# A gated-linear-attention and mixture-of-experts layer on one core: a reordered start, an earlier weight copy, and a last stage that adds on GpSimd and reads PSUM

## The chip, the cores and the metric

The kernel runs on one core of a Trainium2 chip. The metric is device time in microseconds; the time before is 534.63 us, the median of three runs.

## The reference, cut to what matters

```python
x = inputs                                   # 32 sequences of 256 tokens, 128 features, float32
q, k, v = heads(x @ Wq), heads(x @ Wk * SCALE), heads(x @ Wv)       # 16 heads, 4 and 8 wide
g = exp(log_sigmoid(x @ Wg1 @ Wg2) / 16)                            # decay
state_t = state_{t-1} * g_t + k_t v_t ;  o_t = q_t . state_t        # a scan over time
o = silu(x @ Wg + bg) * normalise_per_head(o) @ Wo
x = layernorm(x + o)
logits = x @ gate_w.T ; two best of 8 experts, softmax over the two
y = sum over the two of weight * (silu(x @ w1[e]) @ w2[e])
out = layernorm(x + y)
```

## The kernel before

Nothing is scheduled by a tool: each engine has its own hand-written program, and semaphores tie them together. The 8192 tokens go through three stages.

**The attention units.** There are 16 units of 512 tokens. For each unit TensorE (`values`, `keys`, `decays`, `queries`, `gate_inputs`, all through `project`, L736) makes five projections; ScalarE copies values and keys out of PSUM (`copy_v` L535, `copy_k` L529) and computes the softplus of the decay (L509, L516, L523); VectorE forms the log sigmoid (`log_sigmoid_d`, L968); ScalarE takes its exponential (`decay_exp`, L544). The values go to memory and come back spread over partitions in four groups (`spread_values`: L364 writes, L368 reads one transfer for each group). VectorE multiplies each group by the keys (`keys_values`, L976), scans it (`scan`, L984) and multiplies by the queries (`product`, L994). All units but the first and the last few run in loops whose body is software-pipelined over three units. Ahead of the first unit stands a set-up: the decay weights Wg1 Wg2 are multiplied on TensorE (L828, L831) and copied to `wx` on VectorE (L962), and VectorE also folds the centring into the router's weights (L1084), converts small tables (L1088 to L1093) and copies `wo_wogw` (L1095), all before the first L968. SyncE issues the loads of units 2 and 3 before it waits for the values of unit 1.

GpSimd scatters each token's row to its two experts' regions in memory (`scatter`, L470).

**The expert tiles.** There are 56 tiles of 256 rows and then 23 of 128. For tile k TensorE transposes the rows of tile k+1 (`turn_rows`, L732), makes `hidden` of tile k (L883, L879 in the short tiles) and `outputs` of tile k-1 (L898). VectorE splits rows and first-layer weights into two parts of reduced precision (`split_rows` L1180 and L1182, `copy_weights` L1165 and L1167), works out each row's weight and destination (`fields`, L1346 to L1355), and between them computes the table of the later tiles in 18 pieces (`late_table`). `table_sb` counts its finished parts; L1252 writes the one that makes it 4, for which TensorE waits before `turn_rows` of tile 4. ScalarE applies silu (L662), weighs the outputs (`weigh`, L675) and makes the leading part of the rows (`lead_rows`, L693). GpSimd sends the rows back to memory (L488).

**The last stage.** The 64 blocks of 128 tokens are handled in 16 groups of four. SyncE loads the two experts' rows of a group into `y0` and `y1` (L432), eight groups ahead. For all groups but the first TensorE adds the two by two matmuls with the identity into PSUM (`add_up`, L947 and L948). VectorE adds the residual row `yres` (L1380; for group 0 L1375 and L1377), takes four `bn_stats` (L1389) and four `bn_aggr` (L1398), and `final_shift` (L1406). ScalarE takes the root (L571, L573) and applies scale and shift to three of the four blocks (`final_apply`, L719), reading and writing `yres`; GpSimd applies them to the fourth (L497). SyncE stores the group (L439), and only after that store is issued does it issue the load of the group nine later. The ScalarE program goes `final_root(s)`, `final_apply(s - 1)`; the VectorE program `final_add(s)`, `final_stats(s - 1)`, `final_shift(s - 2)`, `final_aggr(s - 1)`.

## Time and profile before

| | us |
|---|---|
| median of three runs | 534.63 (533.94 to 538.74) |
| profiled execution, its own time | 532.11 |
| its span | 530.3 |
| TensorE busy | 465.2 (88%) |
| VectorE busy | 400.7 (76%) |
| ScalarE busy | 362.0 (68%) |
| GpSimd busy | 296.9 (56%) |

Engines run side by side, so busy shares do not add up to the span, and each is a mean over the three stages. What a change in one stage is worth is read from the stage's own timeline: which engine works without a gap there, and which wait ends last. The profiled execution takes 1.8 us more than its span, outside of what the trace shows.

### The profile page before, as it was taken

To read this page: it belongs to the slowest core of one execution; us is meant where nothing else is said; L and a number is where in the kernel's file an instruction comes from. 1 tells how busy PE (TensorE), PEld (TensorE's weight loads), DVE (VectorE), ACT (ScalarE), POOL (GpSimd) and SP (SyncE) were. 2 spreads that over 40 slices of the span, in tenths; PEclk is the share of its full clock that TensorE was granted. 3 is DMA by queue.
4 is the path that set the end of the run, shared out by engine and by line. 5 is a ranking of instruction groups with operands and counts; after the bars stand their busy time and mean duration, and the time that the engine had idled before them with its cause. 6 is when DMAs were issued, how large, how long until landed. Compare 5 with 4: busy or idle time off the path is not lost. (4 is left out here: it accounts for less than half of the span.)

```text
span 530.3 us, 13020 instructions
## 1 busy us (share of the span) xinstructions
PE 465.2 (88%) x2860; PEld 343.3 (65%) x2861; DVE 400.7 (76%) x1311; ACT 362.0 (68%) x957; POOL 296.9 (56%) x289
## 2 busy tenths in 40 slices
PE   5798888888888887759999999999999999992991
PEld 2244444444444443459999999999999999891430
DVE  0999999999999999977777666666666555551795
ACT  3688888888888888564666555665566656452487
POOL 0004777777777777767755565555655564442121
PEclk9999999999999999898999999999999999997897
DMA  5455656666445444133432222222222222114895
GB/s 200 158 159 185 199 199 201 201 199 199 160 160 166 162 142 131 51 93 117 122 100 73 79 76 81 73 72 80 75 69 77 77 67 64 47 56 144 283 369 160
DMA packets 53848, 70.60 MB, mean 133 GB/s; under 512 B 8346, under 2 KB 32029, under 8 KB 53808
## 3 DMA queue, kind: packets, MB, share of 16 engines
q1 hardware_dynamic: 45392, 53.17, 32.2%
q0 software_dynamic: 8416, 16.99, 9.8%
q8 instruction: 13, 0.21, 0.2%
q14 instruction: 27, 0.22, 0.2%
HBM read 43.56 MB, written 27.03 MB: 133 GB/s over the span
## 5 line engine op out<-in xcount | busy, mean ns | idle before, releaser
L470 POOL DMA_INDIRECT expert_rows<-yres,slot x128 | 151.5, 1183 | 94.5 <-issue 80.8
L488 POOL DMA_INDIRECT expert_out<-yo,fdst x135 | 137.2, 1017 | 97.5 <-ACT yo L675 70.1
L898 PE MATMUL ps<-w2s,kv 128*128 x1080 | 136.0, 278 | 0.2
L898 PEld LDWEIGHTS ps<-w2s,kv 128*128 128x128 f32 x1080 | 128.7, 193 | 1.6 <-issue 0.3
L675 ACT ACTIVATE yo<-ps,fw 128x128 f32<-128x128 f32 x135 | 43.4, 364 | 85.1 <-PE ps L898 38.0
L883 PE MATMUL ps<-xb,state_r 128*128 128x256 f32 x672 | 93.5, 289 | 4.4 <-issue 3.5
L662 ACT ACTIVATE kv<-ps 128x512 f32<-128x512 f32 (+1 forms) x158 | 84.7, 538 | 13.9 <-PE ps L879 4.3
L883 PEld LDWEIGHTS ps<-xb,state_r 128*128 128x128 f32 x672 | 83.2, 189 | 6.8 <-issue 4.6
L736 PE MATMUL ps<-xs,wx 128*128 128x512 f32 x160 | 78.7, 607 | 5.5 <-DMA wx<-projections 4.1
L984 DVE TENSOR_TENSOR_SCAN state<-dec,kv 128x512 f32<-128x512 f32 x64 | 74.7, 1207 | 0.0
L772 PE MATMUL ps<-state,others_c 128*128 128x512 f32 x128 | 66.1, 622 | 5.3 <-DVE state L994 3.7
L736 PEld LDWEIGHTS ps<-xs,wx 128*128 128x128 f32 x160 | 30.4, 193 | 43.1 <-issue 35.8
L1182 DVE TENSOR_TENSOR xb<-ps,xb 128x256 fp32r<-128x256 f32 x56 | 23.8, 425 | 30.6 <-ACT xb L693 27.9
L772 PEld LDWEIGHTS ps<-state,others_c 128*128 128x128 f32 x128 | 21.2, 192 | 37.2 <-DVE state L994 28.0
L1165 DVE CAST state_r<-w1s 128x512 fp32r x56 | 26.2, 468 | 23.3 <-PE ps L883 20.6
L994 DVE TENSOR_TENSOR state<-qs,state 128x512 f32<-128x512 f32 x64 | 41.9, 677 | 0.2 <-issue 0.2
L976 DVE TENSOR_TENSOR kv<-kv,ks 128x512 f32<-128x512 f32 x64 | 41.9, 682 | 0.0
L1167 DVE TENSOR_TENSOR state_r<-w1s,state_r 128x512 fp32r<-128x512 f32 x56 | 39.3, 702 | 1.9
L796 PE MATMUL ps<-wo_wogw,go 128*128 128x136 f32 x128 | 20.0, 301 | 23.5 <-DVE go L1007 20.4
L796 PEld LDWEIGHTS ps<-wo_wogw,go 128*128 128x128 f32 x128 | 16.7, 198 | 27.3 <-DVE go L1007 23.4
L732 PE MATMUL ps<-setup_c,xl 128*128 128x128 f32 x135 | 27.6, 274 | 0.1
L497 POOL TENSOR_SCALAR yres<-yres,crs,csh 128x128 f32<-128x128 f32 x16 | 7.2, 450 | 36.6 <-DVE csh L1406 36.6
(136 smaller groups left out, 675.2 us busy)
## 6 DMA issues: line engine op xcount, KB each, us to landing
kv<-values SPq DMA_DIRECT2D x64, 256.0 KB, 3.4
xl<-expert_rows SPq DMA_DIRECT2D x56, 131.0 KB, 2.1
xs<-x SPq DMA_DIRECT2D x16, 256.0 KB, 4.6
values<-vs SPq DMA_DIRECT2D x16, 256.0 KB, 2.0
state<-expert_out SPq DMA_DIRECT2D x16, 256.0 KB, 4.6
w1s<-expert_out SPq DMA_DIRECT2D x16, 256.0 KB, 5.1
out<-yres SPq DMA_DIRECT2D x16, 256.0 KB, 3.3
expert_out<-yo,fdst POOLq DMA_INDIRECT x135
```

Source lines behind the costliest of these rows:

```text
L470: pool.indirect_dma_start(out=rows, out_offset=bass.IndirectOffsetOnAxis(ap=slot[:, s % 2, m:m + 1], axis=0), in_=yres[:, s * TL + t, :], ...
L488: pool.indirect_dma_start(out=ybuf, out_offset=bass.IndirectOffsetOnAxis(ap=fdst[:, s.of(RB), t:t + 1], axis=0), in_=yo[:, s.of(RB), t, :] ...
L662: nc.scalar.activation(hb[:, s.par, 2 * b:2 * b + 2, 0:n], ps[:, 2 * s.par + b, :].rearrange("p (f t) -> p f t", f=2)[:, :, 0:n], ACT.Silu ...
L675: nc.scalar.activation(yo[:, s.of(RB), t, :], ps[:, 5 + s.par, t * D:(t + 1) * D], ACT.Copy, scale=fw[:, s.of(RB), t:t + 1]).then_inc(yo_s ...
L736: nc.tensor.matmul(bank, wx[:, w, :], xs[:, s.of(XB)], start=True, stop=True).then_inc(done, 1)
L772: mm = nc.tensor.matmul(obank, cen[:, g, :], state[:, s.par, g], start=(g == 0), stop=(g == G - 1))
L883: mm = nc.tensor.matmul(ps[:, 2 * s.par + f // 2, (f % 2) * TS:(f % 2 + 1) * TS], wb1[:, s.par, a, f * P:(f + 1) * P], xb[:, s.par, b, :], ...
L898: mm = nc.tensor.matmul(ps[:, 5 + s.par, t * P:(t + 1) * P], hb[:, s.par, f, t * P:(t + 1) * P], w2s[:, bass.ds(e, 1), f, :].rearrange("p ...
L976: v.tensor_tensor(kv[:, s.par, g], kv[:, s.par, g], ks[:, s.par], ALU.mult).then_inc(kv_sb, 1)
L984: v.tensor_tensor_scan(state[:, s.par, g], dec[:, s.par], kv[:, s.par, g], 0.0, ALU.mult, ALU.add).then_inc(scan_sb, 1)
L994: v.tensor_tensor(state[:, s.par, g], qs[:, s.par], state[:, s.par, g], ALU.mult).then_inc(qst_sb, 1)
L1167: v.tensor_tensor(wb1[:, s.par, 1, :], whole, wb1[:, s.par, 0, :].bitcast(F32), ALU.subtract).then_inc(bw_sb, 1)
```

## The change

It has three parts. (1) The start. TensorE runs seven matmuls on a tile of zeros (`blank`, in `go`) before its first data arrives. The first unit's order becomes values, set-up of the decay, decay, keys, queries; on ScalarE the softplus and the decay's exponential stand around `copy_k`; on VectorE the router's two operations move behind the scans, and the four groups go multiply, scan, multiply, scan, one by one. SyncE spreads the values of unit 1 before it loads units 2 and 3. (2) The expert tiles. VectorE copies the weights of tile 2 before the last unit's slots, and in each later tile before it splits the rows; the pieces of the later table come one tile later; TensorE makes the outputs of tile 1 before the hidden layer of tile 2; ScalarE does silu of tile 1 before the leading rows of tile 2. (3) The last stage. For groups 1 to 14 GpSimd adds `yres` to `y0` in memory of the core, TensorE adds that to `y1` in PSUM, and `bn_stats` and all four applications read PSUM; the VectorE addition and GpSimd's application are gone. Groups 0 and 15 are added on VectorE; group 15 is applied by ScalarE (two blocks) and VectorE (two). Group 0 is added and its statistics taken before group 1. Eight matmuls whose result is not used stand before the first `add_up`.

```diff
@@ scalar, start
-            for stage in (copy_v, copy_k, softplus_in, softplus_exp, softplus_ln, copy_q):
+            for stage in (copy_v, softplus_in, softplus_exp, softplus_ln, copy_k, decay_exp, copy_q):
@@ sync, start
             spread_values(Step(0, 0, XB), 0)
+            spread_values(Step(0, 1, XB), 1)
             for k in range(2, XB):
                 load_x(Step(0, k, XB), k)
@@ tensor, start
+            pe.wait_ge(setup_dve, 1)
+            for _ in range(7):
+                nc.tensor.matmul(ps[:, 7, :], blank[:, 0:P], blank[:, 0:UNIT], start=True, stop=True)
+            pe.wait_ge(proj_in, 16)
             values(Step(0, 0, XB), 0)
             pe.wait_ge(setup_in, 32)
             nc.tensor.transpose(tbank[0:16, 0:P], wg1, idn).then_inc(wg1t_ps, 1)
-            keys(Step(0, 0, XB), 0)
...
-            for stage in (decays, queries, gate_inputs):
-                stage(Step(0, 0, XB), 0)
+            decays(Step(0, 0, XB), 0)
+            keys(Step(0, 0, XB), 0)
+            queries(Step(0, 0, XB), 0)
@@ vector, the first unit
+            def first_unit(s):
+                log_sigmoid_d(s, 0)
+                keys_values(s, 0, 0)
+                scan(s, 0, 0)
+                dve.wait_ge(gw_ps, 1)
+                v.scalar_tensor_tensor(out=gw, in0=ps[:, 6, 0:E], scalar=-1.0 / D, in1=gw, op0=ALU.mult,
+                                       op1=ALU.add).then_inc(gw_sb, 1)
+                keys_values(s, 0, 1)
+                scan(s, 0, 1)
+                product(s, 0, 0)
...
@@ scalar, expert tiles
+                if k == 1:
+                    silu(s, k)
                 lead_rows(s + 1, None if k is None else k + 1)
-                silu(s, k)
+                if k != 1:
+                    silu(s, k)
@@ tensor, expert tiles
             turn_rows(Step(0, 2, RB), 2)
+            pe.wait_ge(y_sb, UNITS * TL)
+            outputs(Step(0, 1, RB), 1)
@@ vector, expert tiles
             mask_sums(last, UNITS - 1)
+            copy_weights(Step(0, 2, RB), 2)
             dve.wait_ge(cnt_ps, 1)
...
+                if k is None or k > 1:
+                    copy_weights(s + 1, kn)
                 if k != 0:
                     split_rows(s + 1, kn)
-                    copy_weights(s + 1, kn)
                 fields(s, k)
-                late_table(k)
+                if k is not None:
+                    late_table(k - 1)
@@ gpsimd, last stage
-            for s in range(GROUPS):
...
-                pool.wait_ge(csh_sb, s + 1)
-                nc.gpsimd.tensor_scalar(last, last, crs[:, s % 2, CG - 1:CG], csh[:, s % 2, CG - 1:CG],
-                                        ALU.mult, ALU.add).then_inc(cl_sb, 1)
+            for s in range(1, GROUPS - 1):
+                pool.wait_ge(y_in[s % RC], (s // RC + 1) * 32)
+                first = y0[:, s % RC]
+                nc.gpsimd.tensor_tensor(first, first, yres[:, s * CG:(s + 1) * CG, 0:D], ALU.add).then_inc(yp_sb, 1)
@@ tensor, last stage
-                wait(pe, yr_sb, s - 3)
-                nc.tensor.matmul(bank, idn, y0[:, s % RC].rearrange("p t d -> p (t d)"), start=True, stop=False)
-                nc.tensor.matmul(bank, idn, y1[:, s % RC].rearrange("p t d -> p (t d)"), start=False, stop=True
+                wait(pe, co_sb, (s - 3) * CG)
+                nc.tensor.matmul(bank, idn, y1[:, s % RC].rearrange("p t d -> p (t d)"), start=True, stop=False)
+                pe.wait_ge(yp_sb, s)
+                nc.tensor.matmul(bank, idn, y0[:, s % RC].rearrange("p t d -> p (t d)"), start=False, stop=True
@@ scalar, last stage
-                for t in range(CG - 1):
-                    row = yres[:, s * CG + t, 0:D]
-                    nc.scalar.activation(row, row, ACT.Identity, bias=csh[:, s % 2, t:t + 1],
-                                         scale=crs[:, s % 2, t:t + 1]).then_inc(co_sb, 1)
+                for t in range(CG if s < GROUPS - 1 else LAST_ACT):
+                    nc.scalar.activation(yres[:, s * CG + t, 0:D], summed(s, t), ACT.Identity,
+                                         bias=csh[:, s % 2, t:t + 1], scale=crs[:, s % 2, t:t + 1]).then_inc(co_sb, 1)
@@ vector, last stage
+            final_add(0)
+            final_stats(0)
+            final_aggr(0)
+            for s in range(1, GROUPS - 1):
+                final_stats(s)
+                final_shift(s - 1)
+                final_aggr(s)
```

VectorE around the first unit, before: the router's and table operations, the log sigmoid, four multiplications (`kv`), the scans (`state<-dec,kv`) and the products (`state<-qs,state`).

```order
L1084 SCALAR_TENSOR_TENSOR setup_c<-ps,setup_c 128x8
...
L1093 CAST yres<-dest_i 128x64
L1095 COPY wo_wogw<-ps 128x136
L968 SCALAR_TENSOR_TENSOR soft<-ps,soft 128x512
L976 TENSOR_TENSOR kv<-kv,ks 128x512 x4
L984 SCALAR_TENSOR_TENSOR state<-dec,kv 128x512 x3
L994 TENSOR_TENSOR state<-qs,state 128x512 x2
L984 SCALAR_TENSOR_TENSOR state<-dec,kv 128x512
L994 TENSOR_TENSOR state<-qs,state 128x512 x2
L968 SCALAR_TENSOR_TENSOR soft<-ps,soft 128x512
```

The same place on VectorE in the changed kernel, up to the second scan.

```order
L1115 CAST yres<-dest_i 128x64
L993 SCALAR_TENSOR_TENSOR soft<-ps,soft 128x512
L1001 TENSOR_TENSOR kv<-kv,ks 128x512
L1009 SCALAR_TENSOR_TENSOR state<-dec,kv 128x512
L1122 SCALAR_TENSOR_TENSOR setup_c<-ps,setup_c 128x8
L1001 TENSOR_TENSOR kv<-kv,ks 128x512
L1009 SCALAR_TENSOR_TENSOR state<-dec,kv 128x512
L1019 TENSOR_TENSOR state<-qs,state 128x512
```

The first scan moves up from behind four multiplications to behind one, and the two router operations stand between scans.

TensorE where the units hand over to the tiles, before: the last of `outputs` of tile 0, the transposes of tiles 2 and 3 (`setup_c,xl`), `hidden` of tile 2 (`xb,state_r`), and `outputs` of tile 1.

```order
L898 MATMUL ps<-w2s,kv 128x128 x5
L732 MATMUL ps<-setup_c,xl 128x128 x4
L883 MATMUL ps<-xb,state_r 128x256 x12
L893 TENSOR_LOAD exp_i
...
L898 MATMUL ps<-w2s,kv 128x128 x5
L732 MATMUL ps<-setup_c,xl 128x128 x2
```

The same place on TensorE in the changed kernel; L918 is `outputs`, L745 the transposes, L903 `hidden`.

```order
L918 MATMUL ps<-w2s,kv 128x128 x5
L745 MATMUL ps<-setup_c,xl 128x128 x2
L913 TENSOR_LOAD exp_i
...
L918 MATMUL ps<-w2s,kv 128x128 x5
L745 MATMUL ps<-setup_c,xl 128x128 x2
L903 MATMUL ps<-xb,state_r 128x256 x12
L745 MATMUL ps<-setup_c,xl 128x128 x2
```

The outputs of tile 1 now stand between the transposes of tile 2 and those of tile 3, and ahead of `hidden` of tile 2.

## Rows read from the trace of the kernel before

**Rows 1.** Two stretches: window, length, busy PE, PEld, DVE, ACT, POOL; clock, DMA, GB/s
```profile
50.00:100.00 50.00, 44.10 (x175) 21.66 (x176) 49.11 (x122) 44.13 (x104) 37.54 (x31) 1.00 0.59 189
...
300.00:350.00 50.00, 49.73 (x430) 49.01 (x429) 30.71 (x100) 30.37 (x88) 29.24 (x29) 1.00 0.26 75
```

**Rows 2.** Timeline of the last stage: its beginning, one period, its end
```profile
490.03 2.08 PE L947 MATMUL ps<-state,setup_c 128*128 128x512 f32 x2 [10.09 <-DMA w1s<-expert_out]
...
495.74 0.30 ACT L571 ACTIVATE cln<-cmv,eps 128x4 f32<-128x4 f32 x1 [14.09 <-DVE cmv L1398]
...
511.17 0.66 DVE L1380 TENSOR_TENSOR yres<-ps,yres 128x512 f32<-128x512 f32 x1
511.29 0.30 ACT L571 ACTIVATE cln<-cmv,eps 128x4 f32<-128x4 f32 x1 [0.23 <-DVE cmv L1398]
...
511.73 1.25 ACT L719 ACTIVATE yres<-yres,csh,crs 128x128 f32<-128x128 f32 x3
...
513.20 0.30 ACT L571 ACTIVATE cln<-cmv,eps 128x4 f32<-128x4 f32 x1 [0.22 <-DVE cmv L1398]
...
525.16 2.40 ACT L719 ACTIVATE yres<-yres,csh,crs 128x128 f32<-128x128 f32 x6
```

**Rows 3.** Timeline of the start: start us, us, engine, operation, count, idle before
```profile
4.12 2.07 PE L736 MATMUL ps<-xs,wx 128*128 128x512 f32 x2 [4.12 <-DMA wx<-projections]
...
8.83 2.55 SPq L368 DMA_DIRECT2D kv<-values  x4
...
9.28 0.36 DVE L962 COPY wx<-ps 128x64 f32<-128x64 f32 x2 [2.56 <-PE ps L831]
...
9.73 2.84 PE L736 MATMUL ps<-xs,wx 128*128 128x512 f32 x6 [0.50 <-DVE eps L964]
...
12.19 0.63 ACT L523 ACTIVATE soft<-soft 128x512 f32<-128x512 f32 x1
...
13.79 0.68 DVE L968 SCALAR_TENSOR_TENSOR soft<-ps,soft 128x512 f32<-128x512 f32 x1
...
14.39 2.49 DVE L976 TENSOR_TENSOR kv<-kv,ks 128x512 f32<-128x512 f32 x4
...
14.60 0.63 ACT L544 ACTIVATE dec<-soft 128x510 f32<-128x510 f32 x1 [1.29 <-DVE soft L968]
...
23.67 0.68 DVE L968 SCALAR_TENSOR_TENSOR soft<-ps,soft 128x512 f32<-128x512 f32 x1
```

**Rows 4.** DMA issues of the page: count, KB each, median us to landing
```profile
kv<-values SPq DMA_DIRECT2D x64, 256.0 KB, 3.4
```

**Rows 5.** Timeline where the attention units hand over to the expert tiles
```profile
234.60 2.05 PE L898 MATMUL ps<-w2s,kv 128*128 x16
...
237.19 1.08 ACT L662 ACTIVATE kv<-ps 128x512 f32<-128x512 f32 x2
...
239.59 1.94 PE L883 MATMUL ps<-xb,state_r 128*128 128x256 f32 x12 [2.50 <-issue]
...
241.07 0.17 DVE L1252 TENSOR_SCALAR exp_i<-texp 128x29 int32<-128x29 f32 x1
...
241.33 3.32 PE L898 MATMUL ps<-w2s,kv 128*128 x16
...
244.37 0.25 PEld L732 LDWEIGHTS ps<-setup_c,xl 128*128 128x128 f32 x2
```

**Rows 6.** One microsecond of the hand-over, columns as in rows 1
```profile
242.00:243.00 1.00, 1.00 (x6) 1.00 (x6) 0.84 (x2) 0.26 (x2) 0.69 (x2) 0.50 0.77 174
```

**Rows 7.** Groups by line and shape: count, busy us, mean ns, idle before
```profile
L719 ACT ACTIVATE yres<-yres,csh,crs 128x128 f32<-128x128 f32 x48 | 19.9, 478 | 0.0
...
L592 ACT ACTIVATE osq<-ps 128x128 f32<-128x128 f32 x64 | 17.2, 280 | 9.4 <-PE ps L796 8.6 <-DVE i L1025 0.6
...
L608 ACT ACTIVATE yres<-ps,lrs 128x128 f32<-128x128 f32 x32 | 9.1, 374 | 0.0
...
L497 POOL TENSOR_SCALAR yres<-yres,crs,csh 128x128 f32<-128x128 f32 x16 | 7.2, 450 | 36.6 <-DVE csh L1406 36.6
```

More of the change, by code:

```diff
@@ L64 @@
 RC = 8
+LAST_ACT = 2
 class Step:
@@ L847, in body @@
                 decays(s + 1, kn)
+                if k == 0:
+                    pe.wait_ge(gw_sb, 1)
+                    nc.tensor.matmul(ps[:, 7, 0:DE], wot, idn_gw, start=True, stop=True).then_inc(wogw_ps, 1)
+                if k == 1:
+                    pe.wait_ge(gw_sb, 2)
                 if k2 == EARLY:
@@ L937, in bodyb @@
                     pe.wait_ge(table_sb, 8)
-                outputs(s - 1, k1)
+                if k != 2:
+                    outputs(s - 1, k1)
             steps(pe, 2, RB, FULL - 1, FULL + RB - 1 - (FULL - 1) % RB - 1, RB, bodyb)
@@ L1400, in final_shift @@
             def final_shift(s):
-                if not 0 <= s < GROUPS:
-                    return
                 dve.wait_ge(crs_sb, s + 1)
-                wait(dve, co_sb, (s - 1) * (CG - 1))
-                wait(dve, cl_sb, s - 1)
+                wait(dve, co_sb, (s - 1) * CG)
                 v.scalar_tensor_tensor(out=csh[:, s % 2], in0=cmv[:, s % 2, :, 0], scalar=-1.0, in1=crs[:, s % 2],
                                        op0=ALU.mult, op1=ALU.mult).then_inc(csh_sb, 1)
-            for s in range(GROUPS + 2):
-                final_add(s)
-                final_stats(s - 1)
-                final_shift(s - 2)
-                final_aggr(s - 1)
+            final_add(0)
+            final_stats(0)
+            final_aggr(0)
+            for s in range(1, GROUPS - 1):
+                final_stats(s)
+                final_shift(s - 1)
+                final_aggr(s)
+            last = GROUPS - 1
+            final_add(last)
+            final_shift(last - 1)
+            final_stats(last)
+            final_aggr(last)
+            final_shift(last)
+            dve.wait_ge(csh_sb, GROUPS)
+            for t in range(LAST_ACT, CG):
+                row = yres[:, last * CG + t, 0:D]
+                v.tensor_scalar(row, row, crs[:, last % 2, t:t + 1], csh[:, last % 2, t:t + 1], ALU.mult, ALU.add
+                                ).then_inc(cl_sb, 1)
 _OUT = (P, TT, D)
```

78 lines of the change are left out of this document (40 added, 38 removed).

## Prediction

> **What bounds the kernel now.** I read the busy time by stretch first, then the timeline of three places: the start, the hand-over from units to expert tiles, and the last stage. In the units VectorE works 49.1 of 50 us, in the tiles TensorE 49.7 of 50 [rows 1]. So a delay or a gain at the start is carried through both: VectorE's program begins its unbroken run there, and TensorE's at the hand-over. In the last stage the period of one group is 1.91 us, from one root on ScalarE to the next (511.29 to 513.20) [rows 2]. ScalarE is idle 0.22 us of it, waiting for VectorE; VectorE's round of addition, statistics, shift and aggregation is the bound. The stage has no steady state before 495.74, where ScalarE takes the first root, 5.7 us after TensorE's first matmul there at 490.03 [rows 2]. The reader should see three separate prizes, none of them in the 88% of TensorE.
>
> **Part 1, the start.** Before, the chain is: values matmul (4.12 to 6.19), set-up of the decay, which ends with the copies of `wx` at 9.28 to 9.64, decay projection at 9.73, end of the softplus at 12.82, first log sigmoid at 13.79, and the second unit's log sigmoid at 23.67 [rows 3]. What goes: the keys matmul stood ahead of the set-up's second matmul and takes as long as the values one, 2.07 us. VectorE's set-up operations held the log sigmoid for 13.79 - 12.82 = 0.97 us. The early matmuls may bring the first real ones to the higher clock: one projection took 2.07 us at 4.12, and three took 2.84 at 9.73, so up to 1 us for the values [rows 3]. If they come too late, the decay projection is itself slower by 1 us. Log sigmoid: 13.79 - 0.97 - 2.0 = 10.8, less 1.3 with the high clock from the first projection (values and transposition), plus 0.8 without it at all: 9.5 to 11.6, I take 10.5.
> But another input ends last. The group loads are issued from 8.83 [rows 3] and the median one lands 3.4 us after its issue [rows 4], so at 12.2; they depend on the values alone and gain 0 to 1 us. That puts the first group at 11.2 to 12.2, I take 11.4; its multiplication takes 0.7 (four took 2.49, with some overlap), and the scan starts at about 12.1. The decay is ready at 10.5 + (14.60 - 13.79) + 0.63 = 11.95: a near tie [rows 3]. From the first scan on VectorE has left: of the old 9.88 us between the two log sigmoids (13.79 to 23.67) all but the 0.6 of the log sigmoid and the 0.6 of the first multiplication, 8.7, plus about 0.4 for the two router operations, plus 0.1 for each of the three multiplications on whose own end a scan now waits [rows 3]: 9.4. The second unit starts at 21.5 instead of 23.67: **2.2 us gained, range 1.2 to 2.7**. Loads of units 2 and 3 now wait behind unit 1's spreading; queued behind them on SyncE is only the padding row, and the values of unit 2 aren't needed before VectorE has done all of unit 1. I cost this at nothing; VectorE's 10 us of unit 1 hide it.
>
> **Part 2, the hand-over.** Before, TensorE ends the outputs of tile 0 at 236.65 and then waits until 239.59, because VectorE copies the weights of tile 2 only after the table and the split. Then comes `hidden` of tile 2, and outputs of tile 1 at 241.33 with 3.32 us where the same 16 matmuls took 2.05 at 234.60; the granted clock of that microsecond is 0.50, the 1.2 GHz level, after the idle time before [rows 5, 6]. Tile 3 begins at 244.37. After: the silu of tile 1 (ScalarE, 237.19 before) no longer stands behind the leading rows of tile 2, which need the transposes after the outputs of tile 0; so it is done when these outputs end, and the outputs of tile 1 fill the gap from about 236.9 to 238.95, transposes 0.25, `hidden` of tile 2 until 240.9. What is late next is the table: tile 3 waits for `table_sb` 4. Its last row stood at 241.07 and two things come before it now: the weights of tile 3 (about 1.6 us with the register load) with the fields of tile 2 (0.6), less what the copy for tile 2 left (it went ahead, in idle time). I get 241.24 + 2.2 - 0.4 = 243.05. So tile 3 starts at 243.1, **1.2 us gained**; the idle 2.2 us could again cost the clock, up to the 1.3 us (3.32 - 2.05) that it cost before, hence 0 to 1.6. In the later tiles TensorE works without a gap, and the new order on VectorE is hidden by it: 0.1.
>
> **Part 3, the last stage.** VectorE's addition (0.66 us, L1380) leaves its round, which falls to about 1.3 us [rows 2]. Next is ScalarE. Its round is root and exponential, 511.73 - 511.29 = 0.44, and four applications instead of three. Before, one takes 478 ns from SBUF, and a run of six takes 2.40 us: a pitch of (2.40 - 0.48)/5 = 0.385 [rows 2, 7]. From PSUM with one pointer operand it is 374 ns, with none 280, so a pointer costs 94; with two, 468 ns [rows 7]. The trace has no pitch for that form. Bounds: 0.25 (the pitch of the one-pointer form, estimated as its 374 ns less the overlap of roughly 0.12) and 0.385 (nothing gained over SBUF). I take 0.355, near the upper end, since 478 and 468 are near. A round is then 0.44 + 4 x 0.355 + 0.02 = **1.88 us**, hardly less than 1.91. TensorE needs four records for a group; six took 2.84 us at the high clock [rows 3], so 1.7 to 1.9, just under.
> So the gain is not the period but the head. Group 0 no longer waits on group 1's addition. Group 1: loads in at 490.03; GpSimd's addition, then the second matmul (about 1.05), statistics 0.9, shift and aggregation 0.65: root of group 1 at 493.9 if GpSimd needs 1.2 us. It stood at 495.74 + 1.9 = 497.6 before. The applications of group 0 come from SBUF, so root 2 is at 495.95 and root 14 at 495.95 + 12 x 1.88 = 518.5. Then VectorE adds group 15 (1.4, dependent), shift, statistics and aggregation (1.4): root 15 at 520.7, applications of group 14 until 522.6, two of group 15 until 523.4, store. Before, ScalarE ended at 525.16 + 2.40 = 527.56 and the span at 530.3, so 2.7 us for the store: end at 526.15, **4.1 us gained, range 2.3 to 6.3** by the pitch.
> GpSimd's addition of 512 elements from two inputs isn't in the trace. Its nearest row is the tensor_scalar on 128 elements, 450 ns [rows 7]: at least 0.45, at most 4 x 0.45 x 2 = 3.6 us. I take 1.2, as much of those 450 ns will be fixed cost.
> The Trainium skill (GPSIMD Engine Reference, 2.1 Instruction dispatch) states about 2.5 cycles an element as the floor for two inputs; at its 1.2 GHz that makes an estimated 1.07 us, and the sum would stay as it is.
>
> **Sum.** 2.2 + 1.2 + 0.1 + 4.1 = 7.6; less 0.4 for small collisions on GpSimd's side (first rival): 7.2 us. From the profiled execution's 532.11 that is 524.9; it lay 2.5 us under the median of 534.63, so I forecast **527.4**.
>
> **The rivals.**
> (a) The statistics chain is held by GpSimd. VectorE's shift has two inputs in SBUF and stands before the aggregation on which the next root waits. The round from root to next root without delay is about 1.3 us; if the shift waits for a whole GpSimd addition of 1.2 it becomes 2.5, for half 1.9. Groups 1 to 9 have their data early, so there GpSimd adds without pause: nothing is lost up to half an addition, 0.6 at a whole one; 9 x 0.25 = 2.2, that is 1.8 more than my 0.4: 529.2. Nothing in the trace of before shows the two side by side. The Trainium skill (SBUF — State Buffer, Who interferes with whom) says that a VectorE instruction with two SBUF inputs and a GpSimd instruction that reads SBUF exclude each other for a whole instruction, and by it this rival would hold. No run here shows it yet.
> (b) ScalarE is quicker from PSUM than I take it (pitch 0.28). Then TensorE's 1.75 sets the pace: 12 x 0.13 = 1.6 less: 525.5.
> (c) The start and the hand-over give little: the group loads come as before, and the clock falls again in the new idle time. Then 2 of 3.5 us are lost: 529.5.
> (d) Slower: GpSimd sets the pace. With a price g the sums of group 14 are ready at 490 + 14 g, the root 14 follows 2.6 us later (second matmul, statistics, shift and aggregation), the end 7.65 after that: 500.3 + 14 g. The old end plus my other gains of 3.5 is 533.8, so it decides from g = 2.4 us on. At 2.9 the end is at 540.9 less 3.5, 7.1 later than before: 541.7. For it speaks 450 ns for 128 elements with one input; against it, that fixed costs are in these 450.
>
> **How the numbers follow.** Forecast 0.45, (a) 0.17, (b) 0.18, (c) 0.15, (d) 0.05. A measurement of this kernel can tell about 1%, 5.3 us, from no change. Forecast and (b) are faster than that nearly always, (a) and (c) about half the time or a bit more: faster 0.82, within 1% 0.13, slower 0.05. The range leaves out (d) and the best of (b): 522.5 to 531.
>
> **What would show it.** Right: second L968 counterpart at about 21.5; tile 3 at about 3.5 us earlier than before; root to root 1.85 to 1.92 us with ScalarE without a gap; applications near 0.47 us. Wrong: ScalarE waiting for VectorE in groups 2 to 9 (a), for TensorE (b), TensorE's second matmul always waiting for GpSimd (d), or loads that end after 514 and set the pace, as 16 loads of 512 KB and stores of 256 KB must pass.

## The result

Before: 535.5 us, median of 4 runs (533.94 to 538.74). After: **529.1 us**, median of 4 (527.05 to 530.91). The ratio is 0.9874, 95% interval 0.9837 to 0.9911: 6.7 us less by the ratio. The same kernel was timed again beside the first experiments: 529.84 against 535.76, ratio 0.9882 (0.9849 to 0.9915).

The profiled execution of after took 529.19 us, span 527.4; that of before 532.11, span 530.3. So the two traces differ by 2.9 us only, less than half of what the timed runs differ by: before's profiled execution was faster than the median of each of its series. That matters for how its rows may be used, and comes back below.

To see where the time went I cut each span at the same seven marks, read off the timelines: VectorE's third and sixteenth (last) log sigmoid, the first hidden-layer matmul of tile 0, of tile 4 and of tile 57 (tiles are counted from 0; this is the second of the short ones, here called half tiles), the last tile's, and the first issue of a `y` load. Columns are the lengths in us.

| | to 3rd log sigmoid | units | hand-over to tile 0 | tiles 0 to 4 | tiles 4 to 57 | half tiles | to y load | last stage |
|---|---|---|---|---|---|---|---|---|
| before | 36.55 | 171.62 | 23.07 | 16.80 | 183.86 | 44.79 | 6.77 | 46.84 |
| after | 35.28 | 171.59 | 25.25 | 17.07 | 180.83 | 45.74 | 6.79 | 44.85 |

The start gives 1.3 us and the hand-over to tile 0 takes 2.2 back. The 3.0 us of tiles 4 to 57 I had not forecast at all. The last stage gives 2.0, not 4.1.

**The start.** Timeline of after, against [rows 3]:
```profile
1.18 3.17 PE L841 MATMUL ps<-go 128*128 128x512 bf16 x7 [1.18 <-DVE go L982]
4.57 2.04 PE L749 MATMUL ps<-xs,wx 128*128 128x512 f32 x2 [0.23 <-DMA wx<-projections]
...
8.01 2.84 PE L749 MATMUL ps<-xs,wx 128*128 128x512 f32 x6 [0.49 <-DVE eps L989]
11.13 0.69 DVE L993 SCALAR_TENSOR_TENSOR soft<-ps,soft 128x512 f32<-128x512 f32 x1 [2.66 <-ACT soft L535]
...
12.34 0.69 DVE L1001 TENSOR_TENSOR kv<-kv,ks 128x512 f32<-128x512 f32 x1 [0.52 <-DMA kv<-values]
...
13.07 1.22 DVE L1009 TENSOR_TENSOR_SCAN state<-dec,kv 128x512 f32<-128x512 f32 x1
...
22.40 0.68 DVE L993 SCALAR_TENSOR_TENSOR soft<-ps,soft 128x512 f32<-128x512 f32 x1
```
The values projection still takes 2.04 us after seven early matmuls, so the first log sigmoid is at 11.13, not 10.5, and the first group's load is what VectorE waits for last (0.52 us). From the scan at 13.07 to the second log sigmoid there are 9.33 us; I had worked out 9.4.

**The hand-over.** TensorE's timeline in after, against [rows 5]:
```profile
215.49 2.18 PE L809 MATMUL ps<-wo_wogw,go 128*128 128x136 f32 x8 [3.75 <-DVE go L1032]
217.46 5.60 PE L785 MATMUL ps<-state,others_c 128*128 128x512 f32 x8
...
228.23 2.08 PE L809 MATMUL ps<-wo_wogw,go 128*128 128x136 f32 x8 [3.07 <-DVE go L1316]
...
237.67 2.05 PE L918 MATMUL ps<-w2s,kv 128*128 x16
...
243.97 0.44 PE L745 MATMUL ps<-setup_c,xl 128*128 128x128 f32 x2 [2.61 <-DVE exp_i L1293]
...
245.89 3.33 PE L918 MATMUL ps<-w2s,kv 128*128 x16
```
The outputs of tile 1 do run early and at full clock (237.67, 2.05 us). But tile 3 waits 2.61 us for the table until 243.97, and the outputs of tile 2 behind it take 3.33 us: the granted clock of the microsecond 246 to 247 is 0.50, the 1.2 GHz level. The slow outputs were moved by a tile, not removed. From tile 0 to tile 3 the part gained what was forecast, 12.0 us instead of 13.4 between their first hidden-layer matmuls; then tile 3 took 5.03 us where it took 3.43 before. The forecast of 243.1 counts from the old start; together with the 2.2 us of part 1 it put tile 3 some 3.5 us earlier than before, and it came 0.5 us earlier (243.97 against 244.48).

Ahead of this, the projection after 3.75 us of idle time and the next one after 3.07 take 2.18 and 2.08 us. In the trace of before the second of them had full clock behind the same idle time:
```profile
228.28 1.17 PE L796 MATMUL ps<-wo_wogw,go 128*128 128x136 f32 x8 [3.09 <-DVE go L1275]
```

**The last stage.** Timeline of after around group 3, where two things hold the round, against [rows 2]:
```profile
495.06 0.28 ACT L583 ACTIVATE cln<-cmv,eps 128x4 f32<-128x4 f32 x1
495.30 1.10 PE L968 MATMUL ps<-w1s,setup_c 128*128 128x512 f32 x2 [0.58 <-ACT yres L734]
...
495.49 1.49 ACT L734 ACTIVATE yres<-ps,csh,crs 128x128 f32<-128x128 f32 x4
...
495.71 0.92 DVE L1438 SCALAR_TENSOR_TENSOR csh<-cmv,crs 128x4 f32<-128x4 f32 x1
...
496.95 0.30 ACT L583 ACTIVATE cln<-cmv,eps 128x4 f32<-128x4 f32 x1
...
498.27 0.91 DVE L1438 SCALAR_TENSOR_TENSOR csh<-cmv,crs 128x4 f32<-128x4 f32 x1
...
499.50 0.30 ACT L583 ACTIVATE cln<-cmv,eps 128x4 f32<-128x4 f32 x1 [0.62 <-DVE cmv L1433]
```
And the groups of after by line and shape, against [rows 7]:
```profile
L734 ACT ACTIVATE yres<-ps,csh,crs 128x128 f32<-128x128 f32 x56 | 20.8, 451 | 0.0
L510 POOL TENSOR_TENSOR state<-state,yres 128x512 f32<-128x512 f32 x14 | 16.5, 1179 | 14.5 <-DMA w1s<-expert_out 13.7
```
Four applications take 1.49 us, a pitch of (1.49 - 0.45)/3 = 0.35, and GpSimd's addition takes 1.18: both as forecast. What was not: VectorE's shift of 128x4 elements takes 0.92 us instead of 0.14 while GpSimd adds, and TensorE starts a group's sum only when ScalarE has finished the applications of the group four earlier, which lie in the same PSUM bank (0.58 us idle, released by ACT). Thirteen rounds, root 1 (493.08) to root 14 (518.93), take 1.99 us each. I had 1.88 against the 1.91 of the one period in [rows 2]; over all thirteen, before's own mean is 1.96 (497.62 to 523.14).

### The profile page after: what moved, and what is told of

The parts are those of the page before. It is cut to its first block and busy times, and to the rows that moved or that the text cites. A ratio compares the mean times of both kernels' runs of the same rounds, so it can differ in the third digit from the quotient of the medians.

```text
span 527.4 us, 13035 instructions
## 1 busy us (share of the span) xinstructions
PE 472.0 (90%) x2879; PEld 346.0 (66%) x2880; DVE 395.0 (75%) x1301; ACT 363.8 (69%) x971; POOL 305.0 (58%) x287
## 5 line engine op out<-in xcount | busy, mean ns | idle before, releaser
L501 POOL DMA_INDIRECT expert_out<-yo,fdst x135 | 134.9, 999 | 98.0 <-ACT yo L688 70.3
L918 PE MATMUL ps<-w2s,kv 128*128 x1080 | 135.9, 278 | 0.3 <-issue 0.2
L918 PEld LDWEIGHTS ps<-w2s,kv 128*128 128x128 f32 x1080 | 128.5, 193 | 2.0 <-issue 1.4
L903 PE MATMUL ps<-xb,state_r 128*128 128x256 f32 x672 | 93.4, 288 | 1.0 <-issue 1.0
L903 PEld LDWEIGHTS ps<-xb,state_r 128*128 128x128 f32 x672 | 83.4, 189 | 1.3 <-issue 1.3
L749 PE MATMUL ps<-xs,wx 128*128 128x512 f32 x160 | 77.6, 601 | 0.9 <-DVE eps L989 0.5
L785 PE MATMUL ps<-state,others_c 128*128 128x512 f32 x128 | 67.7, 634 | 4.9 <-DVE state L1019 2.7
L1206 DVE CAST state_r<-w1s 128x512 fp32r x56 | 24.5, 438 | 38.0 <-issue 24.0
L745 PE MATMUL ps<-setup_c,xl 128*128 128x128 f32 x135 | 28.2, 279 | 2.8 <-DVE exp_i L1293 2.6
L1396 DVE TENSOR_SCALAR fw<-fwd 128x2 f32<-128x2 f32 (+1 forms) x79 | 20.7, 262 | 12.8 <-DVE fwd L1392 7.5
```

The source lines that it names most:

```text
L501: pool.indirect_dma_start(out=ybuf, out_offset=bass.IndirectOffsetOnAxis(ap=fdst[:, s.of(RB), t:t + 1], axis=0), in_=yo[:, s.of(RB), t, :] ...
L749: nc.tensor.matmul(bank, wx[:, w, :], xs[:, s.of(XB)], start=True, stop=True).then_inc(done, 1)
L785: mm = nc.tensor.matmul(obank, cen[:, g, :], state[:, s.par, g], start=(g == 0), stop=(g == G - 1))
L903: mm = nc.tensor.matmul(ps[:, 2 * s.par + f // 2, (f % 2) * TS:(f % 2 + 1) * TS], wb1[:, s.par, a, f * P:(f + 1) * P], xb[:, s.par, b, :], ...
L918: mm = nc.tensor.matmul(ps[:, 5 + s.par, t * P:(t + 1) * P], hb[:, s.par, f, t * P:(t + 1) * P], w2s[:, bass.ds(e, 1), f, :].rearrange("p ...
```

## Experiments: the parts one by one

Three series were timed, each beside its own runs of before: the four of this section's beginning (before 535.76, 28 runs), then the two pairs, the banks and the pacing (535.84, 24 runs), then the last four (536.19, 14 runs).

**The same kernel again.** No edit; `a_again`.

> The changed kernel itself, timed in the same rounds as its parts. If the parts add up, its gain is the sum of the three; by theory A that is 1.3 + 1.2 + 2.0 = 4.5 us, by theory B with C 0 + 0 + 4 = 4 us, and by the medians so far 6.4 us. A second trace shows how much of the 2.9 us between the two traced spans is chance: the start and the last stage should repeat to 0.2 us, the hand-over not.

Measured: 529.84 (528.63 to 530.59), ratio 0.9882, so 6.3 us less, more than either sum. In the second trace neither the start (35.66 us, not 35.28) nor the last stage (45.65, not 44.85) repeats to 0.2 us.

**Part 1 alone.** The kernel before with the start of the change:
```diff
+            for _ in range(7):
+                nc.tensor.matmul(ps[:, 7, :], blank[:, 0:P], blank[:, 0:UNIT], start=True, stop=True)
...
+            first_unit(Step(0, 0, XB))
```


> The kernel before with part 1 alone (the start). Theory A: VectorE begins the second unit 1.3 us earlier, as in the trace of the changed kernel (22.40 against 23.67), and everything behind it moves along, so the time falls by 1.3 us, some 534.2 against 535.5. Theory B: the gain is spent at the hand-over, where TensorE may run at the lower clock whatever the start is; then the time stays within 0.5 us of the kernel before, and the trace shows the heads of the last unit ending at about 223.1 as before.

Measured: 532.71 (531.14 to 534.85), ratio 0.9943 (0.9921 to 0.9965): 3.1 us gained, more than theory A's 1.3, and theory B is out.

**Part 2 alone.** The order of silu, outputs, weights' copies and table steps:
```diff
+                if k is None or k > 1:
+                    copy_weights(s + 1, kn)
                 if k != 0:
                     split_rows(s + 1, kn)
-                    copy_weights(s + 1, kn)
```


> The kernel before with part 2 alone (order at the hand-over). Theory A: tile 3 starts about 1.2 us earlier than 244.37, the time falls by 1.2 us. Theory B: TensorE waits for the table ahead of tile 3 (2.6 us in the changed kernel) and pays for it with the lower clock in tile 3's outputs (3.3 instead of 2.0 us), so nothing is gained: within 0.5 us of the kernel before.

Measured: 536.33, ratio 1.0012 (0.9989 to 1.0035): nothing gained, as in theory B, and its trace has B's wait (2.70 us for the table, then 5.00 us for tile 3).

**Part 3 alone.** The last stage:
```diff
+                nc.gpsimd.tensor_tensor(first, first, yres[:, s * CG:(s + 1) * CG, 0:D], ALU.add).then_inc(yp_sb, 1)
...
-                    v.tensor_tensor(group, ps[:, s % 4, :].rearrange("p (t d) -> p t d", d=D), group, ALU.add).then_inc(yr_sb, 1)
```


> The kernel before with part 3 alone (the last stage). Theory A: from the first load of the stage to the end of the span 44.85 us as in the changed kernel, against 46.84 before, so 2.0 us less. Theory C: the part is worth more than its two traces show, since the four executions of the changed kernel lie 6.4 us under those of before and the other two parts are small: 4 us less.

Measured: 534.83, ratio 0.9991 (0.9961 to 1.0021): 0.5 us less by the ratio, 0.9 by the medians; theory C is out, and theory A's 2.0 lies at the edge of the interval. The last stage of its trace is 45.65 us.

The three alone are worth about 3 us together, the whole 6.3. So I tried pairs.

**Parts 1 and 2** (the change without its last stage):

> Parts 1 and 2 of the change (start, and order around the hand-over), the last stage as before. The three parts run alone gave -3.05 (start), +0.6 (tiles) and -0.9 us (last stage) against 535.76, the whole change about -6. Theory A, the last stage is worth 2 to 3 us and its single run came out low because the start of that execution was late: here 532.5, so that the last stage is the difference to the whole. Theory B, the parts need one another (a start ahead of time and tiles 0 and 1 turned earlier meet at the hand-over): here 530.5 or less, the last stage worth under 1 as when it was alone.

Measured: 531.38, ratio 0.9933 (0.9904 to 0.9963).

**Parts 1 and 3** (the tiles as before):

> Parts 1 and 3, the tiles as before. Theory A (the tiles' part is worth nothing, the rest adds up): equal to the whole change within 1 us, about 529.8. Theory B (the tiles' part pays once the start is early): 531.5 to 532.5, 2 us above the whole. In both, the gap that TensorE has ahead of tile 3 on the table's second piece is gone, since the two range instructions stand a tile earlier again.

Measured: 532.95 (528.21 to 534.84), ratio 0.9941 (0.9911 to 0.9971). The first lies midway between its two theories; the second is 0.5 us above theory B, whose gap ahead of tile 3 is indeed gone. The intervals, 1.6 us to each side, are as wide as the parts. The stretches between the marks tell more, since each part sits in its own:

| stretch | executions without the part | with it | difference |
|---|---|---|---|
| to 3rd log sigmoid (part 1) | 36.55, 39.16, 37.15, 39.70: mean 38.1 | ten, 34.83 to 36.78: mean 35.4 | -2.7 |
| hand-over to tile 0 | 23.07, 24.93, 25.24, 24.50, 24.46: mean 24.4 | eight with part 2, 22.91 to 25.25: 24.5 | 0 |
| tiles 0 to 4 (part 2) | 16.80, 16.52, 15.27, 17.49, 17.49: 16.7 | eight, 17.07 to 17.94: 17.3 | +0.6 |
| tiles 4 to 57 (part 2's order in the loop) | 183.86, 183.66, 183.81, 183.74: 183.8 | ten, 180.82 to 181.46 (one is the `o_swap` run below): 181.0 | -2.8 |
| half tiles (part 2) | 44.79, 45.96, 44.79, 44.71, 45.25: 45.1 | eight, 45.39 to 45.90: 45.6 | +0.5 |
| last stage (part 3) | 46.84, 46.01, 47.56, 46.40, 46.74: 46.7 | 45.65, 46.57, 44.85, 45.65: 45.7 | -1.0 |

They sum to -5.4 us, near the measured 6.3. One thing doesn't fit: the rows of part 2 give -1.7, but the timed runs have it at +0.6 alone, at about -0.5 beside part 1 (0.9933 against 0.9943) and at -3.2 beside parts 1 and 3 (0.9882 against 0.9941), each with 1 to 2 us to either side. The trace of part 2 alone does show the shorter tiles 4 to 57; why its timed runs don't is open.

Among the executions without part 1, before's own profiled one has the shortest start of all. What made two of the other three longer is TensorE (the third, `b_last`, lost its 0.6 us between the second and the third log sigmoid). The decay, key and query projections in the timeline of before:
```profile
9.73 2.84 PE L736 MATMUL ps<-xs,wx 128*128 128x512 f32 x6 [0.50 <-DVE eps L964]
```
and in that of the `o_swap` run, whose start is the same code:
```profile
10.12 5.49 PE L736 MATMUL ps<-xs,wx 128*128 128x512 f32 x6 [0.50 <-DVE eps L964]
```
The same three projections at half the speed. Of four executions with the old start two were slow here (4.31 and 5.49 us), of ten with the seven early matmuls one (5.49 in `b_start`); the nine others had 2.84. So part 1 is worth more than a comparison with before's lucky profile shows. Whether the early matmuls make the slow case rarer, two of four against one of ten can't tell, and no run separates them from the new order.

What holds the new start back is the first group's load. In the ten executions it is issued at 8.76 to 9.49 us, where before had 8.83, and the first multiplication stands at 11.88 to 12.59; in eight of them VectorE waits for the load last. In `z_all` below, the values projection ran at full clock (1.15 us), the log sigmoid came at 10.01 instead of 11.13, and the second unit still began at 22.65, later than after's 22.40:
```profile
12.59 0.69 DVE L1010 TENSOR_TENSOR kv<-kv,ks 128x512 f32<-128x512 f32 x1 [1.88 <-DMA kv<-values]
```
The values went out 1.3 us earlier there (the write is issued at 5.97, not 7.27), but 3.52 us passed until the load was issued, not 1.98; why is open.

The length of the hand-over to tile 0 goes with TensorE's clock. The second projection there stands behind 3.07 to 3.09 us of idle time in all thirteen executions without spare matmuls at this place. In three it takes 1.17 us (before, `p_start_tiles`, `z_cold`) and the hand-over 22.9 to 23.1 us; in the ten others it takes 2.06 to 2.15 us, and the hand-over 24.5 to 25.3. So the 2.2 us that the hand-over gave back in the pair of profiles are before's luck; no effect of the change shows there.

**Where the 3.0 us in the tiles come from.** In every trace with the old order each fourth tile from tile 21 on takes 3.76 to 3.81 us instead of 3.43, eight times, 2.7 us in all. I undid the rest of the change and kept this alone:
```diff
+                ahead = k is None and not s.late
+                if ahead:
+                    copy_weights(s + 1, kn)
                 if k != 0:
                     split_rows(s + 1, kn)
-                    copy_weights(s + 1, kn)
+                    if not ahead:
+                        copy_weights(s + 1, kn)
```


> The kernel before with one edit: in the rolled loop over the full tiles (not in the unrolled tiles, not in the half ones) VectorE copies the next tile's weights ahead of splitting its rows. In the traces without part 2 every fourth full tile from the twenty-first on takes 3.76 to 3.81 us instead of 3.43, eight times, with VectorE's cast of the weights late on TensorE's path; with part 2 none does. Theory A (the loop's turn-around sits ahead of the weights' copy, which TensorE waits for, and costs nothing ahead of the split): the stretch from the fifth tile to the half tiles falls from 183.8 to 180.9 us and the time by 2.7 to 3.0 us against before, to about 533. Theory B (the gain comes from another edit of part 2, the table's later steps or the copies of tile 2 put ahead): every fourth tile still takes 3.76 us and the time stays at 535.8.

Measured: 532.98, ratio 0.9918 (0.9888 to 0.9948): theory A. Tiles 4 to 57 take 180.84 us, and no tile is long. VectorE and TensorE in before, at one of the long tiles:
```profile
306.45 1.67 PE L883 MATMUL ps<-xb,state_r 128*128 128x256 f32 x12
...
307.70 0.42 DVE L1182 TENSOR_TENSOR xb<-ps,xb 128x256 fp32r<-128x256 f32 x1 [0.51 <-ACT xb L693]
...
308.91 0.47 DVE L1165 CAST state_r<-w1s 128x512 fp32r x1 [0.78 <-PE ps L883]
309.42 0.74 DVE L1167 TENSOR_TENSOR state_r<-w1s,state_r 128x512 fp32r<-128x512 f32 x1
...
310.22 1.69 PE L883 MATMUL ps<-xb,state_r 128*128 128x256 f32 x12
```
The same place with the copy ahead of the split:
```profile
308.13 1.67 PE L883 MATMUL ps<-xb,state_r 128*128 128x256 f32 x12
309.30 0.43 DVE L1165 CAST state_r<-w1s 128x512 fp32r x1 [0.82 <-PE ps L883]
309.76 0.69 DVE L1167 TENSOR_TENSOR state_r<-w1s,state_r 128x512 fp32r<-128x512 f32 x1
310.37 0.42 DVE L1182 TENSOR_TENSOR xb<-ps,xb 128x256 fp32r<-128x256 f32 x1
311.56 1.67 PE L883 MATMUL ps<-xb,state_r 128*128 128x256 f32 x12
```
In before VectorE is idle 0.78 us ahead of this cast, 0.34 to 0.45 ahead of those of the other tiles from tile 18 on, and the weights are ready at 309.42 + 0.74 = 310.16, just ahead of TensorE's start at 310.22, which a period of 3.43 would have put at 309.88. With the copy ahead the cast still waits 0.82 us, but the weights are ready at 310.45 and TensorE starts on time at 311.56. At the seven later long tiles the delay looks different: VectorE is idle 0.55 us, and the cast itself takes 0.70 us instead of 0.43:
```profile
322.74 0.70 DVE L1165 CAST state_r<-w1s 128x512 fp32r x1 [0.55 <-PE ps L883]
```
The delay comes once per turn of the rolled loop of four tiles. What makes it is not shown; that the new order hides it is.

## Experiments: the last stage

**Eight PSUM banks.**
```diff
-            return ps[:, s % 4, t * D:(t + 1) * D]
+            return ps[:, s % 8, t * D:(t + 1) * D]
...
-                bank = ps[:, s % 4, :]
+                bank = ps[:, s % 8, :]
...
-                wait(pe, co_sb, (s - 3) * CG)
+                wait(pe, co_sb, (s - 7) * CG)
```


> The changed kernel, the last stage's sums in eight PSUM banks instead of four. If the chain sum (1.65) - root and shift - apply (1.5) - bank free - sum sets the mean round of 1.99 us, the round falls to ScalarE's own 1.82 us and the last stage becomes about 13 x 0.1 = 1 to 2 us shorter: 528. If the VectorE shift held by GpSimd's additions sets it, or VectorE itself, nothing changes: 529.8, and the idle time that TensorE had on the applications goes to another wait.

Measured: 526.39 (524.9 to 531.24), ratio 0.9851 (0.9804 to 0.9899); last stage 43.12 us. The last stage is 1.7 and 2.5 us shorter than in the two traces of the changed kernel, so the chain was real, and the loop through PSUM cost time. (The medians differ by 3.4 us; six runs, with 2.5 us to each side, don't fix it closer.) But between roots 7 and 11 the rounds are 2.01 to 2.08, and the timeline says why:
```profile
507.62 1.49 ACT L734 ACTIVATE yres<-ps,csh,crs 128x128 f32<-128x128 f32 x4
507.73 1.18 POOL L510 TENSOR_TENSOR state<-state,yres 128x512 f32<-128x512 f32 x1 [0.90 <-DMA w1s<-expert_out]
...
508.09 0.84 DVE L1438 SCALAR_TENSOR_TENSOR csh<-cmv,crs 128x4 f32<-128x4 f32 x1
...
509.79 1.18 POOL L510 TENSOR_TENSOR state<-state,yres 128x512 f32<-128x512 f32 x1 [0.88 <-DMA w1s<-expert_out]
...
510.17 0.82 DVE L1438 SCALAR_TENSOR_TENSOR csh<-cmv,crs 128x4 f32<-128x4 f32 x1
```
The shift ends when the addition does: 507.73 + 1.18 = 508.91, and 508.09 + 0.84 = 508.93. So an addition and a shift have locked into step, for six rounds.

**GpSimd's additions behind the shift.**
```diff
                 pool.wait_ge(y_in[s % RC], (s // RC + 1) * 32)
+                wait(pool, csh_sb, s - 3)
```


> The changed kernel, each GpSimd addition of the last stage held until the shift of four groups earlier is written, so that it starts just behind a shift and is over before the next. If the additions hold the shift (0.82 to 0.92 us instead of 0.14), the shifts after the first three are 0.14 to 0.2 us long, the distance of roots 3 and 4 falls from 2.55 to 1.9 us, and the time by 0.7 to 1.5 us, to about 528.7. If the shift is long for another reason, its length stays and the time too; if the additions come too late now, TensorE waits for them and the time rises by 1 us or more.

Measured: 529.75, ratio 0.9911 (0.9879 to 0.9943). Every shift from the second on takes 0.14 to 0.16 us, so the additions did hold it. The distance of roots 3 and 4 is 2.10 us, not 1.9. The last stage is 43.9 us in its trace, against 44.85 and 45.65, and the mean round 1.93 against 1.99 and 2.00: a gain of about 1 us or more, which the timed runs (529.75 against 529.84, some 2 us to each side) neither show nor exclude. The four banks now set the round, for which the theories left no place. In its timeline VectorE's statistics wait 1.04 us for TensorE's sum, and the shift behind them is short:
```profile
497.25 0.91 DVE L1427 BATCH_NORM_STATS2 cs<-ps 128x6 f32<-128x128 f32 x4 [1.04 <-PE ps L971]
...
498.07 0.14 DVE L1439 SCALAR_TENSOR_TENSOR csh<-cmv,crs 128x4 f32<-128x4 f32 x1
```

**The spare matmuls taken out.** The changed kernel without
```diff
-            for _ in range(8):
-                nc.tensor.matmul(ps[:, 4, :], idn, wx[:, 0:4, :].rearrange("p w d -> p (w d)"), start=True, stop=True)
```


> The changed kernel without the eight spare matmuls between the last tile and the last stage (they compute nothing that is used). Theory A (TensorE's clock at the first sums sets the head of the last stage): the sums of groups 1 to 3 run at the 1.2 GHz level (1.9 to 2.1 us a pair of matmuls where it is 1.0 to 1.1 at full clock), roots 0 and 1 lie 5.4 us apart instead of 4.1, and the time is 1 to 2 us above the changed kernel's 529.8: 531.3. Theory B (the loads or GpSimd set it): same time within 0.5.

Measured: 529.62, ratio 0.9875 (0.9835 to 0.9915). TensorE's clock did fall, as theory A said, but the time did not rise; with 2.1 us to each side it can't tell the two theories apart, and this execution had the short hand-over (22.98 us). Here are 3 us at the first sums (window, length, TensorE's busy time, granted clock, DMA share, GB/s), in after:
```profile
491.00:494.00 3.00, 3.00 (x8) 1.00 1.03 393
```
in the run with parts 1 and 3, where the eight spare matmuls are in place but the loads landed 3.32 us after them:
```profile
491.00:494.00 3.00, 2.79 (x4) 0.50 1.02 351
```
and without them:
```profile
488.00:491.00 3.00, 3.00 (x5) 0.50 1.02 372
```
So the spare matmuls don't always reach. In after TensorE idled 3.00 us behind them and was granted full clock, with parts 1 and 3 3.32 us and half; there root 1 lies 5.44 us behind root 0, not 4.10. The length of the idle time doesn't sort the cases: `b_last` kept full clock behind 3.04 us, and `a_again` idled 2.40 us only and fell to half within the microsecond 490 to 491 (0.53, then 0.50), in the middle of the first sums:
```profile
489.87 1.92 PE L971 MATMUL ps<-state,setup_c 128*128 128x512 f32 x2
```
Without the spare matmuls the distance of roots 0 and 1 was 4.45: in that execution the first loads landed 5.4 us after the first issue, not 6.4, so what half clock cost is not isolated.

**Banks, pacing and fourteen spare matmuls together.**
```diff
-            for _ in range(8):
+            for _ in range(14):
```


> The changed kernel with three edits to the last stage: eight PSUM banks, GpSimd's additions held behind the shift of four groups earlier, and fourteen spare matmuls instead of eight. If the bank loop and the held shift are the two causes of the mean round of 1.99 us and the clock that of the late head, the round is 1.82 us throughout, the first sums always run at full clock, and the last stage takes 42.0 to 42.5 us (44.85 and 45.65 in the changed kernel, 43.12 with the banks alone): 525.5 to 526. If the transfers bind (the DMA engines' share is 1.05 to 1.09 in the middle of the stage), the round stays at 1.9 to 2.0 and GpSimd waits for loads: 527 to 528.

Measured: 528.61 (525.95 to 529.86), ratio 0.985 (0.9809 to 0.989). The mean round from root 1 to root 14 settles the two causes: 1.99 us in the changed kernel, 1.92 with the banks, 1.93 with the pacing, **1.83 with both**, in which thirteen rounds are 1.80 to 1.98. The transfers don't bind at that pace. But the time is 2.6 us or more above the forecast of 525.5 to 526 (with 2.4 us to each side). Of that, 1.3 to 1.8 us are in the last stage (43.81 us, not 42.0 to 42.5), at its head and by my own edit; the rest is not accounted for:
```profile
479.71 10.89 PE L975 MATMUL ps<-wx,setup_c 128*128 128x512 f32 x25
...
487.77 2.48 POOL L511 TENSOR_TENSOR state<-state,yres 128x512 f32<-128x512 f32 x2 [6.95 <-DMA w1s<-expert_out]
...
490.44 1.02 PE L969 MATMUL ps<-w1s,setup_c 128*128 128x512 f32 x2
```
GpSimd has group 1 at 487.77, TensorE takes it at 490.44, 2.7 us later, still busy with spare matmuls. A float32 matmul of 512 columns is two records of 0.43 us; I had counted it as one.

**The hand-over mended too.**
```diff
+            def spare(n):
+                pe.wait_ge(q_sb, UNITS)
+                for _ in range(n):
+                    nc.tensor.matmul(qbank, idn, wx[:, 0:4, :].rearrange("p w d -> p (w d)"), start=True, stop=True)
...
+                if k == UNITS - 1:
+                    spare(8)
                 project_o(s - 1, k1)
...
+            spare(6)
             project_o(last, UNITS - 1)
...
-                if k is None or k > 1:
+                ahead = not s.late if k is None else 1 < k < WHOLE - RB
+                if ahead:
                     copy_weights(s + 1, kn)
                 if k != 0:
                     split_rows(s + 1, kn)
+                if not ahead and (k is None or k > 1):
+                    copy_weights(s + 1, kn)
                 fields(s, k)
-                if k is not None:
-                    late_table(k - 1)
+                late_table(k)
```


> The kernel of the run before this one with the hand-over mended as well: eight and six spare matmuls on TensorE in its two idle times of 3.75 and 3.07 us ahead of the last two output projections, the table's steps at the tiles where the kernel before had them, and the half tiles in the order of before. If TensorE's clock at the hand-over costs what the rows show (output projections 2.15 us instead of 1.19, heads 5.15 instead of 4.4, first hidden layers up to 5.46 instead of 3.1), the stretch from the last unit's log sigmoid to the first hidden layer falls from 24.6 to 25.3 us to about 23, the wait of 2.6 us for the table goes, and the time is 2.5 to 3.5 us under the run before: 522.5 to 523.5. If the spare matmuls delay the path, or the path there is VectorE's, it is 525.5 to 526, the same as the run before.

Measured: **524.89 us** (524.33 to 525.33, six runs), ratio 0.9783 (0.9749 to 0.9817). It beats both kernels, and its six runs lie within 1.0 us where the fourteen of before spread over 5.2 (the sixes of the other kernels lie within 2.0 to 6.3). TensorE at the hand-over:
```profile
211.89 7.03 PE L819 MATMUL ps<-wx,setup_c 128*128 128x512 f32 x16
218.76 1.09 PE L810 MATMUL ps<-wo_wogw,go 128*128 128x136 f32 x8
219.68 4.18 PE L786 MATMUL ps<-state,others_c 128*128 128x512 f32 x8
...
230.95 1.09 PE L810 MATMUL ps<-wo_wogw,go 128*128 128x136 f32 x8
...
244.51 1.68 PE L911 MATMUL ps<-xb,state_r 128*128 128x256 f32 x12 [1.33 <-DVE xb L1232]
246.03 1.95 PE L926 MATMUL ps<-w2s,kv 128*128 x16
```
The projections are at full clock (1.09 us, not 2.18), the outputs after tile 3 too (1.95, not 3.33), and the 2.61 us for the table are down to 1.33 for the split. Against the run before it: start +0.7 us, hand-over to tile 0 +1.7 us (26.66 from 25.00: the spare matmuls were again too many and delayed both projections), tiles 0 to 4 -2.7, half tiles -1.7, last stage -0.6. So the forecast gain ahead of tile 0 didn't come; it came behind it. Fewer spare matmuls, at the hand-over and in the last stage, would be the next version; it was not tried. The edit has several parts, and I can't say how much of the 2.7 us belongs to the clock and how much to the table, nor what shortened the half tiles to 43.94 us, 0.8 less than in any trace with before's order.

## Why the prediction was right, and where not

The time was 1.7 us above the forecast, well within the range, and the sign right. The sum was right in good part by luck, because its errors offset. Without the 2.8 us of the later tiles, which I had put at 0.1, the time would have been an estimated 531.8 (529.1 + 2.7), outside the range; and the numbers nearest to the measurement are those of rivals (a), 529.2, and (c), 529.5, whose mechanisms were both there. Term by term:

- **Start, 2.2.** Against the profile 1.27: the first log sigmoid came at 11.13, 0.6 late, the first group's multiplication at 12.34, 0.9 late. Over all executions 2.7. VectorE's order held (9.33 us from the scan to the second unit, forecast 9.4). What was mis-sized is the first group's load: I had its multiplication at 11.4, and it came at 11.88 to 12.59, since the load was issued hardly earlier than before or later. The high clock that I had priced for the values projection was not there in after (2.04 us), but that cost nothing: where it was there (`z_all`, 1.15 us), the load kept the second unit at 22.65. The slow decay projection I priced at 1 us; with its two neighbours it cost 1.5 to 2.7 in three of fourteen executions.
- **Hand-over, 1.2.** Wrong. The outputs of tile 1 filled the gap as forecast, and what was "late next", the table, was named. But its wait came out at 2.61 us, and the clock then cost 3.33 - 2.05 = 1.3 us: 1.3 us gained up to tile 3, 1.6 lost in it. The bound I gave as 0 to 1.6 should have gone below nothing. Over all executions tiles 0 to 4 grew by 0.6.
- **Later tiles, 0.1.** The step that failed most: "TensorE works without a gap, and the new order on VectorE is hidden by it". My row had 49.73 us busy of 50 [rows 1], but only 430 matmul records in them; the same stretch of after has 440, 2.3% more work:
```profile
300.00:350.00 50.00, 50.00 (x440) 50.00 (x439) 32.56 (x102) 30.29 (x88) 28.52 (x29) 1.00 0.27 76
```
  Of the 0.34 us by which a long tile is late, only some 0.1 shows as idle time of TensorE. `o_swap` shows the gain by itself: 2.8 to 3.0 us, less 0.5 in the half tiles.
- **Last stage, 4.1.** Mis-sized: 2.0 in the pair of profiles, 1.0 over all. The head was right: root 1 stood 10.5 us behind the first load (493.08 - 482.55), forecast 10.4 (493.9 - 483.46). (In the other traces with part 3 and four banks it stood 10.4 to 12.0 us behind.) But 13 rounds at 1.99 instead of 1.88 cost 1.3, and root 15 came 2.92 us behind root 14, not 2.2 (though the two terms I named for it, 1.4 and 1.4, make 2.8), which with the store makes another 0.8. Against before, the head gained 3.6 us, the rounds lost 0.3 and the end lost 1.3. I took ScalarE's own round for the period and overlooked the loop through the four PSUM banks. ScalarE's own 1.82 appears once both holds are gone.
- **The base.** I took 2.5 us between before's profiled execution and its median as an offset common to both kernels. It was chance in two places, the start (36.55 us against a mean of 38.1) and the hand-over (23.07 against 24.4); after's profiled execution lay at its median.

The rivals. (a), the shift held by GpSimd, is shown: 0.82 to 0.94 us beside an addition, 0.14 once they are kept apart. The Trainium skill (SBUF — State Buffer, Who interferes with whom) has this rule, an exclusive lock on the shared ports, and the traces agree. Its price was not as I set it, though: the bank loop is nearly as long, so that removing either leaves a mean round of 1.92 to 1.93, and the two together give 1.83. (b) didn't happen: the pitch was 0.35, not 0.28, and TensorE's four records of 0.43 us (1.72) set no round. (Its sum has a slip: 527.4 less 1.6 is 525.8.) (c) is shown for the loads and the clock. (d) fell with the measured 1.18 us; the estimate of 1.07 from the Trainium skill (GPSIMD Engine Reference, 2.1 Instruction dispatch) was near.

## What to carry to other kernels

A busy share of 99.5% can hide a delay that returns in every turn of a loop: list the distances between successive tiles, not their mean, before calling an engine's order hidden. Look for two causes of one round, and take both away before pricing either. When an engine idles some microseconds ahead of a dense stretch, read the clock behind the idle time, in more than one execution. A filler has to end before the work is ready: fourteen spare matmuls held group 1 up for 2.7 us, and one matmul's length must be read from the trace first.

## What I had not expected of the hardware

- The same code had TensorE at half or full clock from execution to execution: three projections 2.84 or 5.49 us at the start, first sums at 1.00 or 0.50, and an output projection of 1.17 or 2.15 us behind the same 3.07 us of idle time. In `z_all`, with spare matmuls at three places, six runs lay within 1.0 us; that this is their doing is not shown.
- A shift of 4 elements a partition took up to 1.17 us beside an addition of 1.18 (part 3 alone).
- Once per turn of a rolled loop VectorE is late with one cast in four: by 0.34 us of idle time at the first turn (0.78 instead of 0.44), and at the seven others by 0.1 us of idle time and a cast of 0.70 us instead of 0.43.
